# Rounding the last FFN's fp8 weights on ScalarE and VectorE, in five operations per piece, with none on GpSimd

## The chip, the cores and the metric

The kernel runs on the 8 cores of one Trainium2 chip, each core with its own 4 of 32 batch rows (256 tokens of 256 channels) and all the weights. A core has a matmul engine (TensorE, PE in the profile), a vector engine (VectorE, DVE), an activation engine (ScalarE, ACT), GpSimd (POOL), and SyncE (SP), which here issues the DMAs. They run side by side, each through its own list of instructions in order, and wait for one another through semaphores. The metric is the time on the device in microseconds (us) of the slowest core.

## The reference, cut to what matters

Two layers, each of an attention and an FFN, with a residual behind each. The last FFN's three weights are rounded to float8_e4m3fn and back to float32, and multiplied as such:

```python
x = x + jnp.tanh(g_xattn[0]) * _L0_xattn_ref(_layernorm(x), ctx_512, ctx_512, ...)
x = x + jnp.tanh(g_ffn[0]) * _L0_ffn_ref(_layernorm(x), ...)      # 8 experts, top 2
x = x + jnp.tanh(g_xattn[1]) * _L1_xattn_ref(_layernorm(x), ctx_512, ...)
x = x + jnp.tanh(g_ffn[1]) * _L1_ffn_ref(_layernorm(x), ...)

def _L1_ffn_ref(x, gate_w, up_w, down_w, gate_scale, up_scale, down_scale):
    def _quantized_matmul(x, w, scale):
        wq = w.astype(jnp.float8_e4m3fn).astype(x.dtype)
        return jnp.einsum('bsi,io->bso', x, wq) * scale
    gate = jax.nn.silu(_quantized_matmul(x, gate_w, gate_scale))
    up = _quantized_matmul(x, up_w, up_scale)
    return _quantized_matmul(gate * up, down_w, down_scale)
```

The rounding is done in fp32 arithmetic: adding a number of the right size to a weight and taking it away again leaves the weight with four significant bits; a last step turns what lies beyond fp8's range into not-a-number, as the reference has it.

## The kernel before, in words

Tokens lie on the 128 partitions in two tiles (t = 0, 1). The order of work on each engine is the order in which its block of the program is written, and nothing else sets it; semaphores hold an instruction until its inputs are there. Weights come by DMAs from SyncE's queue, in the written order; the three FFN weights lie in `ffn_raw`, 128 x 1536 numbers each, long before they are used.

The stages, by TensorE's lines: attention of layer 0 (to L1050), the router (L1156), the loop over 8 experts (gate and up, L1171, with weights split by ScalarE and GpSimd into a high and a low half; second product, L1182), with folds of layer 1's weights in between (L1094, L1104), then layer 1: query matmuls (L1207), scores (L1216), transposed probabilities (L1223), context (L1228), projection (L1235), 16 `keep_busy` matmuls on zeros (L1117), the transposes of the normalised y (L1111), 3 more `keep_busy`, and the last FFN: gate and up (L1283), down (L1289). VectorE makes the products behind each expert's gate and up (L682), mixes the experts into `x_res` (L689), subtracts for the low halves (L598, L748), adds the residuals (L753) and does the layer norms: statistics (L499, L505), the variance (L510), seven tiny steps for the reciprocal root (L115 to L121) and the normalised y (L515; L717 where the root comes later).

Each FFN weight is rounded in three pieces of 128x512, nine in all. Per piece there are two steps for the unit (`fp8_unit`: mask out the exponent, L140; clamp and scale, L141) and four for the rounding (`fp8_round`: add, subtract, the overflow term, sum; L147, L149, L151, L152):

- VectorE does all six steps of the gate's first two pieces and the two unit steps of all others (`gate_step`, `unit_step`): 20 of these steps stand in the loop of the experts, four in each of experts 1 to 5, between products and mixes; four behind it and two between the first score maxima.
- GpSimd does the four rounding steps of the six up and down pieces and of the gate's third, 28 operations, behind its work on the expert weights (L444) and the key blocks (L467). In the fourth piece it turns aside for four pieces of layer 1's softmax (`shift1`, L354, and `normalise`, L360). Its last piece ends shortly before the last FFN begins.

TensorE waits for GpSimd's count (`s_q8`) ahead of L1283: six pieces, and the seventh for the last columns of the gate.

## Time and profile before

| | us |
|---|---|
| median of 3 runs | 135.83 (135.42 to 135.85) |
| profiled execution | 135.72 |
| its span, slowest core (core 0) | 133.8 |
| spans of all cores | 131.7 to 133.8 |

| engine, core 0 | busy us | share of the span |
|---|---|---|
| TensorE, matmul | 119.6 | 89% |
| VectorE | 96.6 | 72% |
| GpSimd | 74.6 | 56% |
| ScalarE | 54.0 | 40% |

The span runs from the first to the last instruction of a core; the profiled execution's time is that of the whole launch on the device, with what lies around the spans. Busy shares are means over stages with different limits: a busy TensorE may be on time or run at a lower clock, and an engine with much idle time may still be the one that is waited for. So the chain of waits and the timelines are read stage by stage.

### The profile page before, as it was taken

The numbers are of one execution on the slowest core, as the hardware profiler recorded it, in microseconds if no ns is written. First come the engines' busy times: TensorE is split into PE (matmuls) and PEld (weight loads), VectorE is DVE, ScalarE is ACT, GpSimd is POOL, SyncE is SP. The second block draws the span as 40 slices with busy tenths as digits, with TensorE's granted clock in tenths as the row PEclk, the third lists the DMA queues.
The fourth block names the chain that finished last, engine by engine and source line by source line (L and its number), as shares of the span: only waits on it lengthen the run. The fifth ranks groups of instructions, "written<-read, shape, count | busy, mean of one in ns | idle before, by whom it ended". The sixth has DMA issues, their size and how long they took to land.

```text
span 133.8 us, 2315 instructions; the slowest of 8 cores (131.7 to 133.8 us)
## 1 busy us (share of the span) xinstructions
PE 119.6 (89%) x863; PEld 99.1 (74%) x863; DVE 96.6 (72%) x225; ACT 54.0 (40%) x104; POOL 74.6 (56%) x77
## 2 busy tenths in 40 slices
PE   6869999999899999999999949699979999579970
PEld 2265878787699999999999939398935596159970
DVE  0779395446975339997999995897899944952861
ACT  3173455354656145244221330442695840023820
POOL 4668000051607999275999999840289999900010
PEclk9985699999999999999999999999999999968986
DMA  3999999999999570660998200000000000000002
GB/s 92 239 336 291 326 322 349 342 335 321 354 333 326 201 239 12 223 219 16 213 239 311 107 0 0 2 5 0 0 0 5 0 0 0 0 0 0 5 0 78
DMA packets 4891, 19.54 MB, mean 146 GB/s; under 512 B 528, under 2 KB 1168, under 8 KB 4240
## 3 DMA queue, kind: packets, MB, share of 16 engines
q1 hardware_dynamic: 4880, 19.40, 46.1%
q8 instruction: 7, 0.11, 0.3%
q14 instruction: 4, 0.03, 0.1%
HBM read 19.13 MB, written 0.26 MB: 145 GB/s over the span
## 4 chain that ended last, share of the span: by engine, by line
PE 70%; DVE 19%; DMA 5%; issue 3%; ACT 1%; SPq 1%
PE bank L1171 17%; PE bank L1182 11%; PE bank L1283 5%; PE bank L1207 5%; DMA early_inputs<-in_early 5%; PE bank L1235 4%; PE bank L1094 4%; PE bank L1036 3%; PE bank L1117 2%; PE bank L1289 2%; PE bank L1004 2%; PE bank L1228 2%; PE bank L1018 2%; DVE prob_sum L739 2%; DVE probs L360 2%
## 5 line engine op out<-in xcount | busy, mean ns | idle before, releaser
L444 POOL TENSOR_TENSOR expert_lo<-expert_raw,expert_hi 128x512 fp32r<-128x512 f32 x16 | 21.7, 1382 | 27.9 <-ACT expert_hi L867 20.1
L1182 PE MATMUL bank<-expert_raw,layer_weights 128*128 128x256 f32 x64 | 15.4, 383 | 1.8 <-issue 1.8
L1171 PE MATMUL bank<-yT_hi,expert_hi 128*128 128x256 f32 x64 | 14.1, 302 | 0.0
L1182 PEld LDWEIGHTS bank<-expert_raw,layer_weights 128*128 128x128 f32 x64 | 11.6, 190 | 3.4 <-issue 2.1
L1117 PE MATMUL bank<-zeros_bf 128*128 128x512 bf16 x35 | 11.8, 498 | 1.3 <-POOL zeros_bf L413 1.3
L1171 PE MATMUL bank<-yT_hi,expert_lo 128*128 128x256 f32 x64 | 12.8, 281 | 0.0
L1171 PE MATMUL bank<-yT_lo,expert_hi 128*128 128x256 f32 x64 | 12.8, 281 | 0.0
L867 ACT ACTIVATE expert_hi<-expert_raw 128x1024 fp32r<-128x1024 f32 x8 | 8.5, 1058 | 8.6 <-DMA expert_raw<-in_experts 8.6
L907 ACT ACTIVATE q_cos_sin<-bank 128x256 f32<-128x256 f32 x16 | 5.9, 380 | 13.7 <-PE bank L1171 13.6
L1171 PEld LDWEIGHTS bank<-yT_hi,expert_hi 128*128 128x128 f32 x64 | 10.2, 189 | 0.3
L682 DVE TENSOR_TENSOR layer_weights<-q_cos_sin,bank 128x256 f32<-128x256 f32 x16 | 6.4, 411 | 4.8 <-ACT q_cos_sin L907 4.8
L1171 PEld LDWEIGHTS bank<-yT_lo,expert_hi 128*128 128x128 f32 x64 | 9.8, 188 | 0.0
L1171 PEld LDWEIGHTS bank<-yT_hi,expert_lo 128*128 128x128 f32 x64 | 9.8, 188 | 0.0
L815 ACT ACTIVATE yT_hi<-bank 128x256 fp32r<-128x256 f32 x6 | 2.2, 384 | 17.6 <-PE bank L1111 17.6
L689 DVE SCALAR_TENSOR_TENSOR x_res<-bank,comb,x_res 128x256 f32<-128x256 f32 x16 | 7.0, 474 | 2.9 <-PE bank L1182 2.9
L1117 PEld LDWEIGHTS bank<-zeros_bf 128*128 128x128 bf16 x35 | 4.1, 121 | 6.7 <-issue 3.6
L491 POOL TENSOR_TENSOR y<-y,x_res 128x256 f32<-128x256 f32 x1 | 0.7, 724 | 12.7 <-DVE y L801 12.7
L1094 PEld LDWEIGHTS bank<-a1T_a,layer_weights 128*128 128x128 f32 x64 | 7.6, 192 | 0.1
L1094 PE MATMUL bank<-a1T_a,layer_weights 128*128 128x64 f32 x64 | 7.6, 271 | 0.0
L1235 PE MATMUL bank<-layer_folded 128*128 128x256 f32 x48 | 6.3, 291 | 0.0
L1235 PEld LDWEIGHTS bank<-layer_folded 128*128 128x128 f32 x48 | 5.9, 192 | 0.5 <-issue 0.5
L354 POOL TENSOR_TENSOR probs<-probs,score_max 128x512 f32<-128x512 f32 x2 | 2.1, 1044 | 7.4 <-ACT probs L954 7.4
(188 smaller groups left out, 299.6 us busy)
## 6 DMA issues: line engine op xcount, KB each, us to landing
expert_raw<-in_experts SPq DMA_DIRECT2D x8, 512.0 KB, 12.0
layer_weights<-in_layer SPq DMA_DIRECT2D x2, 1536.0 KB, 14.1
layer_weights<-in_layer SPq DMA_DIRECT2D x1, 2560.0 KB, 13.6
ffn_raw<-in_ffn SPq DMA_DIRECT2D x3, 768.0 KB, 21.0
layer_weights<-in_layer SPq DMA_DIRECT2D x2, 1024.0 KB, 18.6
expert_raw<-in_experts SPq DMA_DIRECT2D x8, 256.0 KB, 9.8
next_inputs<-in_next SPq DMA_DIRECT2D x1, 528.0 KB, 12.7
kv_in<-in_kv SPq DMA_DIRECT2D x1, 512.0 KB, 23.3
```

Source lines behind the costliest of these rows:

```text
L444: G.tensor_tensor(wlo[:, e % RING, cols], raw[:, e % RING, cols], whi[:, e % RING, cols].bitcast(FP32), ALU.subtract).then_inc(s_wl, 1)
L682: V.tensor_tensor(act_[:, e % 2, f], gl[:, f], ps_u[e % 2][f], ALU.mult).then_inc(s_ac, 1)
L689: V.scalar_tensor_tensor(x[:, t], ps_d[e % 2][:, t], comb[:, t, e:e + 1], x[:, t], ALU.mult, ALU.add).then_inc(s_mix, 1)
L867: A.activation(whi[:, e % RING], raw[:, e % RING, EPARTS[0]], ACT.Copy).then_inc(s_wh, 1)
L907: A.activation(gl[:, f], ps_g[e % 2][f], ACT.Gelu).then_inc(s_gl, 1)
L1094: last = mm(ps_fold[i][:, n * DCTX:(n + 1) * DCTX], wq[:, h, c * P:(c + 1) * P], a2[:, h // 2, (h % 2) * DCTX:(h % 2 + 1) * DCTX], start=T ...
L1117: mm(bank[bank_i][:], zeros[:, 0:P], zeros[:], start=True, stop=True)
L1171: last = mm(dst, ww[:, c, o:o + P], yy[:, c], start=(j + c == 0), stop=(j == 2 and c == CT - 1))
L1182: last = mm(ps_d[e % 2][:, t], act_[:, e % 2, f, t * P:(t + 1) * P], w[:, f], start=(f == 0), stop=(f == 1))
L1207: last = mm(ps_qt[i][:, (q % 2) * TOK:(q % 2 + 1) * TOK], w[:, c, q * P:(q + 1) * P], yy[:, c], start=(j + c == 0), stop=(j == 2 and c == ...
L1235: last = mm(ps_y1[t], cc[:, t, q], w[:, q], start=(j + q == 0), stop=(j == 2 and q == NP - 1))
L1283: last = mm(ps_gu[f % NGU][k], w[:, c * FI + f * P:c * FI + (f + 1) * P], yy[:, c], start=(j + c == 0), stop=(j == 1 and c == CT - 1))
```

## The change

The nine pieces are rounded by ScalarE and VectorE together, in five operations: ScalarE spreads a piece (absolute value times a constant, into a buffer `f8c`), VectorE takes the weight away from the larger of that and a least value (`excess`, into `f8t`), VectorE takes the excess away from the same larger number (`rounded`), ScalarE makes the overflow term from the result (`overflow`, into `f8c`), and VectorE adds zero times that to the result (`fp8`, into `ffn_w`). There are two pairs of buffers, used in turn, one in `q_blockdiag` and one in `k_repeated`; ScalarE spreads a piece when the piece two before it is finished. Pieces 0 to 5 (gate and up) run in the loop of the experts, piece 6 behind it and pieces 7 and 8 ahead of, between and behind the last residuals. GpSimd keeps only the softmax pieces. TensorE waits for six pieces ahead of L1283 and for the down pieces inside L1289's loop, and one `keep_busy` matmul of the 16 goes.

```diff
+F8_SPREAD, F8_LEAST = 2.0 ** 20 - 2.0 ** 10, 1.5 * 2.0 ** 14
...
-GATE_STEPS = 14
-WARM = 12, 4, 16, 3
+PIECES = 9
+WARM = 12, 4, 15, 3
...
-def fp8_unit(vector, step, w, unit):
-    if step == 0:
-        return vector.tensor_scalar(unit.bitcast(I32), w.bitcast(I32), 0x7F800000, None, ALU.bitwise_and)
-    return vector.tensor_scalar(unit, unit, 2.0 ** -6, 1.5 * 2.0 ** 20, ALU.max, ALU.mult)
-def fp8_round(eng, step, q, w, unit, t):
-    if step == 0:
-        return eng.tensor_tensor(t, w, unit, ALU.add)
-    if step == 1:
-        return eng.tensor_tensor(t, t, unit, ALU.subtract)
-    if step == 2:
-        return eng.tensor_scalar(unit, t, OVERFLOW, 0.0, ALU.mult, ALU.mult)
-    return eng.tensor_tensor(q, t, unit, ALU.add)
...
-            for j in (1, 2):
-                for i in range(3):
-                    piece = slice(i * FP, (i + 1) * FP)
-                    n = 3 * (j - 1) + i
-                    pool.wait_ge(s_unit, n + 1)
-                    for step in range(4):
-                        chain(fp8_round(G, step, ffw[:, j, piece], ffr[:, j, piece], punit[n], prounded))
-                        if n == 3 and step == 2:
-                            shift1(G, pool, 1, 0)
-                            normalise(G, pool, 0, 0)
-                            shift1(G, pool, 1, 1)
-                            normalise(G, pool, 1, 0)
-                    pool.sem_inc(s_q8, 1)
-            piece = slice(2 * FP, 3 * FP)
-            pool.wait_ge(s_fp8, GATE_STEPS)
-            for step in range(4):
-                chain(fp8_round(G, step, ffw[:, 0, piece], ffr[:, 0, piece], unit, prounded))
-            pool.sem_inc(s_q8, 1)
+            shift1(G, pool, 1, 0)
+            normalise(G, pool, 0, 0)
+            shift1(G, pool, 1, 1)
+            normalise(G, pool, 1, 0)
...
+            def excess(n):
+                dve.wait_ge(s_fc, n + 1)
+                V.scalar_tensor_tensor(f8t[n % 2], f8c[n % 2], F8_LEAST, ffn_piece(ffr, n), ALU.max, ALU.subtract).then_inc(s_fs, 1)
+            def rounded(n):
+                dve.wait_ge(s_fs, n + 1)
+                V.scalar_tensor_tensor(f8t[n % 2], f8c[n % 2], F8_LEAST, f8t[n % 2], ALU.max, ALU.subtract).then_inc(s_ft, 1)
+            def fp8(n):
+                dve.wait_ge(s_fz, n + 1)
+                V.scalar_tensor_tensor(ffn_piece(ffw, n), f8c[n % 2], 0.0, f8t[n % 2], ALU.mult, ALU.add).then_inc(s_q8, 1)
...
                 if e + 1 < NE:
                     product_e(e + 1, 0)
-                    if 1 <= e <= 5:
-                        gate_step(2 * e - 2)
+                    if e:
+                        excess(e - 1)
                     product_e(e + 1, 1)
-                    if 1 <= e <= 5:
-                        unit_step(2 * e - 2)
+                    if e:
+                        rounded(e - 1)
                 mix(e)
-                if 1 <= e <= 5:
-                    gate_step(2 * e - 1)
-                    unit_step(2 * e - 1)
+                if 1 <= e < NE - 1:
+                    fp8(e - 1)
                 if e in FOLD_AT:
                     fold(FOLD_AT[e])
...
-            for k in (10, 11):
-                gate_step(k)
-                unit_step(k)
+            excess(6)
+            rounded(6)
+            fp8(6)
...
-            dve.wait_ge(s_q8, 2)
             maximum1(0, 0)
             shift1(V, dve, 0, 0)
-            for k in range(12, GATE_STEPS):
-                gate_step(k)
...
+            for n in (7, 8):
+                excess(n)
+                rounded(n)
             residual1(0)
+            fp8(7)
             residual1(1)
...
+            fp8(8)
...
+            def spread_(n):
+                act.wait_ge(s_ff[n // 3], 16)
+                if n >= 2:
+                    act.wait_ge(s_q8, n - 1)
+                A.activation(f8c[n % 2], ffn_piece(ffr, n), ACT.Abs, scale=F8_SPREAD).then_inc(s_fc, 1)
+            def overflow(n):
+                act.wait_ge(s_ft, n + 1)
+                A.activation(f8c[n % 2], f8t[n % 2], ACT.Copy, scale=OVERFLOW).then_inc(s_fz, 1)
             gelu(0)
             fold(3)
             weights_high(3)
             for e in range(NE):
                 if e + 1 < NE:
                     gelu(e + 1)
+                if e < 6:
+                    spread_(e)
                 if e + RING < NE:
                     weights_high(e + RING)
                 if e in FOLD_AT:
                     fold(FOLD_AT[e])
+                if 1 <= e < NE - 1:
+                    overflow(e - 1)
...
+            spread_(6)
...
+            overflow(6)
             queries(3)
+            spread_(7)
...
             context_high(0)
             context_high(1)
+            spread_(8)
+            overflow(7)
             load_table(3, ACT.Silu)
+            overflow(8)
...
-                if (CT - 1) * FI + (f + 1) * P > 2 * FP:
-                    pe.wait_ge(s_q8, 7)
...
             for f in range(FT - 1):
+                pe.wait_ge(s_q8, 8 if (f + 1) * C <= 2 * FP else PIECES)
                 pe.wait_ge(s_fal, f + 1)
                 for t in range(NT):
                     ffn_down(t, f)
```

How the lists of instructions move, at three places. The names in the rows are buffers; those of the rounding are `ffn_raw`, `ffn_w`, `q_blockdiag` and `k_repeated`, and before also `a1T_a`, `probs` and `cos_sin_qw`. GpSimd's list before, at the end of its rounding (one operation, then the last two pieces; the last addition, L491, follows):

```order
L152 TENSOR_TENSOR ffn_w<-a1T_a,cos_sin_qw 128x512
L147 TENSOR_TENSOR a1T_a<-ffn_raw,a1T_a 128x512
L149 TENSOR_TENSOR a1T_a<-a1T_a 128x512
L151 TENSOR_SCALAR a1T_a<-a1T_a 128x512
L152 TENSOR_TENSOR ffn_w<-a1T_a 128x512
L147 TENSOR_TENSOR a1T_a<-ffn_raw,q_blockdiag 128x512
L149 TENSOR_TENSOR a1T_a<-a1T_a,q_blockdiag 128x512
L151 TENSOR_SCALAR q_blockdiag<-a1T_a 128x512
L152 TENSOR_TENSOR ffn_w<-a1T_a,q_blockdiag 128x512
```

And now, from the key blocks to the end:

```order
L450 TENSOR_TENSOR kv_blockdiag<-kv_in 64x4x64 x4
L333 TENSOR_TENSOR probs<-probs,score_max 128x512
L339 TENSOR_TENSOR probs<-probs,sum_recip 128x512
L333 TENSOR_TENSOR probs<-probs,score_max 128x512
L339 TENSOR_TENSOR probs<-probs,sum_recip 128x512
L459 TENSOR_TENSOR y<-y,x_res 128x256
```

The rounding is gone from GpSimd's list; the last addition (L491, now L459) follows on the softmax pieces. VectorE's list before, from the last weight folds to the last norm:

```order
L598 TENSOR_TENSOR layer_folded<-bank,layer_folded 128x512 x4
L748 TENSOR_TENSOR layer_folded<-bank,layer_folded 128x8x64 x4
L753 SCALAR_TENSOR_TENSOR x_res<-bank,tanh_gates,x_res 128x256
L499 BN_STATS bn_stats<-x_res 128x6
L753 SCALAR_TENSOR_TENSOR x_res<-bank,tanh_gates,x_res 128x256
L499 BN_STATS bn_stats<-x_res 128x6
L505 BN_AGGR mean_var<-bn_stats 128x2 x2
L510 TENSOR_SCALAR variances<-mean_var 128x2
```

And now:

```order
L566 TENSOR_TENSOR layer_folded<-bank,layer_folded 128x512 x4
L706 TENSOR_TENSOR layer_folded<-bank,layer_folded 128x8x64 x4
L571 SCALAR_TENSOR_TENSOR k_repeated<-k_repeated,ffn_raw 128x512
L576 SCALAR_TENSOR_TENSOR k_repeated<-k_repeated 128x512
L571 SCALAR_TENSOR_TENSOR q_blockdiag<-q_blockdiag,ffn_raw 128x512
L576 SCALAR_TENSOR_TENSOR q_blockdiag<-q_blockdiag 128x512
L711 SCALAR_TENSOR_TENSOR x_res<-bank,tanh_gates,x_res 128x256
L467 BN_STATS bn_stats<-x_res 128x6
L581 SCALAR_TENSOR_TENSOR ffn_w<-k_repeated 128x512
L711 SCALAR_TENSOR_TENSOR x_res<-bank,tanh_gates,x_res 128x256
L467 BN_STATS bn_stats<-x_res 128x6
L473 BN_AGGR mean_var<-bn_stats 128x2 x2
```

Five operations of pieces 7 and 8 now stand ahead of the second residual (L753, now L711), four of them ahead of the first. VectorE's list in the loop before, one expert (its two products L682, its mix L689):

```order
L682 TENSOR_TENSOR layer_weights<-q_cos_sin,bank 128x256
L147 TENSOR_TENSOR q_blockdiag<-ffn_raw,q_blockdiag 128x512
L682 TENSOR_TENSOR layer_weights<-q_cos_sin,bank 128x256
L140 TENSOR_SCALAR probs<-ffn_raw 128x512
L689 SCALAR_TENSOR_TENSOR x_res<-bank,comb,x_res 128x256 x2
L149 TENSOR_TENSOR q_blockdiag<-q_blockdiag 128x512
L141 TENSOR_SCALAR probs<-probs 128x512
```

And now, in the same place of the next expert:

```order
L641 TENSOR_TENSOR layer_weights<-q_cos_sin,bank 128x256
L571 SCALAR_TENSOR_TENSOR k_repeated<-k_repeated,ffn_raw 128x512
L641 TENSOR_TENSOR layer_weights<-q_cos_sin,bank 128x256
L576 SCALAR_TENSOR_TENSOR k_repeated<-k_repeated 128x512
L648 SCALAR_TENSOR_TENSOR x_res<-bank,comb,x_res 128x256 x2
L581 SCALAR_TENSOR_TENSOR ffn_w<-k_repeated 128x512
```

Four rounding steps became three per expert: excess (L571), rounded (L576) and fp8 (L581) on the piece of the expert before.

## Rows read from the trace of the kernel before

**Rows 1.** The page's first line: span and cores.

```profile
span 133.8 us, 2315 instructions; the slowest of 8 cores (131.7 to 133.8 us)
```

**Rows 2.** Cores: span and mean granted TensorE clock.

```profile
core 5: 133.3 us, clock 0.948
```

**Rows 3.** Chain of waits, core 0: start us, length us, engine or cause, line.

```profile
76.20 1.73 PE bank L1182 x8
...
101.11 1.81 DVE probs L360
...
106.29 5.76 PE bank L1235 x48
...
112.08 0.49 DVE x_res L753
...
113.34 0.58 DVE variances L510
...
114.15 1.12 DVE rsqrt_steps L117
...
115.48 0.55 DVE rsqrt_steps L121 x2
...
116.06 1.26 DVE rsqrt_steps L121
...
119.11 1.28 PE bank L1117 x3
120.39 6.21 PE bank L1283 x48
```

**Rows 4.** Timeline, TensorE, 78 to 134: start, length, line; idle before in brackets.

```profile
79.68 1.97 PE L1182 MATMUL bank<-expert_raw,layer_weights 128*128 128x256 f32 x8 [1.75 <-issue]
...
85.35 0.44 PE L1111 MATMUL bank<-early_inputs,y 128*128 128x128 f32 x2 [0.60 <-DVE y L717]
...
102.96 0.66 PE L1223 MATMUL bank<-early_inputs,probs 128*128 128x128 f32 x4 [0.15 <-DVE probs L360]
...
111.88 3.63 PE L1117 MATMUL bank<-zeros_bf 128*128 128x512 bf16 x16
118.00 1.11 PE L1111 MATMUL bank<-early_inputs,y 128*128 128x128 f32 x4 [2.50 <-DVE y L515]
```

**Rows 5.** Timeline, VectorE, 45 to 134 us.

```profile
78.84 0.74 DVE L682 TENSOR_TENSOR layer_weights<-q_cos_sin,bank 128x256 f32<-128x256 f32 x2
...
109.20 0.48 DVE L753 SCALAR_TENSOR_TENSOR x_res<-bank,tanh_gates,x_res 128x256 f32<-128x256 f32 x1 [1.51 <-PE bank L1235]
```

**Rows 6.** Timeline, VectorE, 8 to 36 us, the router's norm.

```profile
32.71 0.16 DVE L117 TENSOR_TENSOR rsqrt_steps<-variances,rstd 128x4 f32<-128x4 f32 x1
...
33.10 0.23 DVE L121 SCALAR_TENSOR_TENSOR rsqrt_steps<-rsqrt_steps 128x4 f32<-128x4 f32 x2
```

**Rows 7.** Timeline, GpSimd, 30 to 134 us.

```profile
34.58 2.50 POOL L444 TENSOR_TENSOR expert_lo<-expert_raw,expert_hi 128x512 fp32r<-128x512 f32 x2 [3.88 <-DVE y L515]
...
112.61 1.27 POOL L147 TENSOR_TENSOR a1T_a<-ffn_raw,q_blockdiag 128x512 f32<-128x512 f32 x1 [0.18 <-POOL ffn_w L152]
...
116.03 1.26 POOL L152 TENSOR_TENSOR ffn_w<-a1T_a,q_blockdiag 128x512 fp32r<-128x512 f32 x1
```

**Rows 8.** Stretches, core 0: length, busy by engine, granted clock, DMA.

```profile
77.00:80.00 3.00, 1.25 (x7) 0.80 (x6) 3.00 (x6) 1.12 (x2) 2.83 (x3) 1.00 0.00 0
118.00:119.00 1.00, 1.00 (x5) 0.89 (x6) 0.27 (x1) 0.28 (x1) 0.00 (x0) 0.52 0.00 0
```

**Rows 9.** Timeline, VectorE, 8 to 36 us, two SBUF inputs.

```profile
9.26 0.47 DVE L556 SCALAR_TENSOR_TENSOR q_cos_sin<-x_rotated,mean_var,cos_sin_qw 128x256 f32<-128x256 f32 x1
9.77 0.69 DVE L558 TENSOR_TENSOR probs<-q_cos_sin 128x512 f32<-128x512 f32 x1
```

**Rows 10.** The page's groups: busy us, mean ns, idle before.

```profile
L867 ACT ACTIVATE expert_hi<-expert_raw 128x1024 fp32r<-128x1024 f32 x8 | 8.5, 1058 | 8.6 <-DMA expert_raw<-in_experts 8.6
```

**Rows 11.** Chain of waits, core 5.

```profile
78.88 0.31 issue
```

32 lines of the change are left out of this document (6 added, 26 removed).

## The prediction

> **What bounds the kernel now.** I read the spans first: core 0 is the slowest with 133.8 us [rows 1], and core 5 comes close with 133.3 us [rows 2]. The profiled execution took 135.72 us, so 1.92 us lie outside the slowest span; the median of the runs shown is 135.83 us, 0.1 us above this execution. Next the chain of waits [rows 3]: in the expert loop, up to 77.93 us, it is TensorE's own matmul work, one expert after another (the last part of each takes 1.73 us), so whatever ScalarE, VectorE or GpSimd do beside it is free as long as it keeps up. Three places behind that are not TensorE's work, and the fp8 rounding stands beside each of them.
>
> The first is the end of the expert loop. TensorE's timeline shows it idle for 1.75 us before the last expert's second product at 79.68 [rows 4]. "issue" is named as the reason, but VectorE's timeline has the two products of gate and up for that expert at 78.84, ending 79.58, just before TensorE starts [rows 5]: VectorE was late, because 20 rounding steps are laced into its five middle experts. A little later TensorE waits 0.60 us for the second y tile.
>
> The second is one wait of 0.15 us at 102.96 for VectorE's normalisation, which took 1.81 us for a 128x512 piece [rows 3, 4].
>
> The third and largest is the last layer norm, from 112.08 to TensorE's transposes at 118.00. Four of its tiny operations, on 128x2 numbers, take 0.58, 1.12, 0.55 (two) and 1.26 us [rows 3]. The same lines on 128x4 numbers at 32.71 and 33.10, where GpSimd was idle for 3.88 us, take 0.16 and, two together, 0.23 us [rows 6, 7]. GpSimd's rounding of the last piece runs from 112.61 through 117.29 [rows 7], over exactly these. TensorE finishes its 16 keep-busy matmuls and idles for 2.50 us [rows 4]; after this idle the granted clock of the microsecond from 118 is 0.52, the lower of its two levels (1.2 GHz), while it was 1.00 across the idle of 1.75 us [rows 8]. So the transposes, the three keep-busy matmuls and the first FFN matmuls run slow as well.
>
> **The change part by part.**
>
> *GpSimd's rounding goes.* All 28 operations leave (7 pieces of 4); what stays after the expert weights are its two shifts, two normalisations and the last addition. On core 0 this is worth, at the third place, (0.58 - 0.16) + (1.12 - 0.16) + (0.55 - 0.23) + (1.26 - 0.16) = 2.80 us, the slow row less the clean one each time. TensorE then has y at 118.00 - 2.80 = 115.20, and its keep-busy matmuls, now 15, end at 111.88 + 15 x 3.63 / 16 = 115.28 [rows 4]. There is no idle left in which the clock could fall, so the four transposes cost 2 x 0.44 instead of 1.11 us and the three keep-busy matmuls 3 x 3.63 / 16 = 0.68 instead of 1.28 us: 0.83 us. The 48 gate and up matmuls take 6.21 us; 48 of the same size at full clock took 5.76 us at 106.29: 0.45 us [rows 3, 4]. At the second place TensorE loses its wait of 0.15 us and no more, since it is next held by its own matmuls.
>
> *VectorE's and ScalarE's new operations.* Each of nine pieces now takes ScalarE two passes over 128x512 (spread, overflow) and VectorE three (excess, rounded, fp8), handed to and fro. None of these forms is in the trace. ScalarE takes 1058 ns for 128x1024 from SBUF [rows 10]; a pass over half of it costs between half, 0.53, and the whole, 1.06 us; I take 0.62. For VectorE's scalar_tensor_tensor on two SBUF inputs there is 0.47 us for 128x256; a tensor_tensor of 128x512 takes 0.69 us [rows 9]. So the price lies between 0.69 us and twice the small one, 0.94 us, and if GpSimd is busy at the same time up to the 1.81 us of the normalisation. I take 0.69, 0.72 with the gap to a step that needs the one before, since the small one carries a per-partition scalar that the new ones do not.
>
> Place one, the loop: per expert VectorE had 4 rounding steps and gets 3, and once the last expert weights are split and the key blocks written, GpSimd no longer runs beside them, so VectorE is back in time at the last experts. The idle before the last second product goes, and with it the slow start, 1.97 against 1.73 us = 0.24 us, and the wait of 0.60 us for y, because TensorE's fold matmuls stand before those transposes and are now the later ones [rows 3, 4]. In the last expert but one VectorE needs product, excess, product, rounded, two mixes and fp8, with one ScalarE pass between; it must be free when the last second product ends, 77.93 + 1.73 = 79.66; mixing ends near 78.8, fp8 near 79.5. That is on time by 0.2 us. If the cover is gone, the cost is what lies beyond these 0.2 us.
>
> Place three, before the residual: excess and rounded of pieces 7 and 8 are put between the last context difference and the first residual, fp8 of piece 7 between the two residuals. The residual of the second tile, its statistics and the whole norm are queued behind them. In the run before VectorE idled 1.51 us before the first residual at 109.20, so it was done at 107.69 [rows 5]. Its normalisation gets shorter by 1.81 - 0.69 = 1.12 us, so it is done between 106.57 and 107.54 (the latter if its inputs come only the 0.15 us earlier). Four steps, the residual with its statistics (0.48 us, and I take as much again) and one step more make 5 x 0.72 + 0.96 = 4.56 us: free between 111.1 and 112.1, wanted at 112.08 - 0.15 = 111.93. So nothing is lost to 0.2 us; I take nothing. At 0.94 a step it is 1.3 us late.
>
> The Trainium skill speaks against this: "Vector Engine (DVE) Microarchitecture Reference", section "Points that are easy to get wrong", says that this kind of operation with two SBUF sources that are not bf16 runs at half throughput. The trace does not agree at 128x256: 0.47 us with two fp32 SBUF inputs [rows 9], hardly more than half of the 0.69 us of the tensor_tensor of twice the size. By the rule the sum would be that of the second rival below.
>
> *The remaining edits cost nothing.* ScalarE's passes fall into its waits for DMA and TensorE; its table loads stay four. Piece 6's fp8 stands before the first score maximum and may delay it by 0.7 us, but two gate steps that stood behind it are gone, and the next maximum waits for TensorE anyway. Piece 8's fp8 stands behind the last y difference, two microseconds before the first FFN product. TensorE's new waits are for pieces done earlier.
>
> **The sum.** The slowest core will change: core 5 idled only 0.31 us where core 0 idled 1.75 [rows 11]. Core 0: 1.75 + 0.24 + 0.60 + 0.15 + 2.80 + 0.83 + 0.45 = 6.82 us, span 127.0. Core 5, with the other terms taken over: 5.38 us, span 127.9. The slowest span plus 1.92 us outside gives 129.8 us.
>
> **The rivals.**
>
> *The clock falls all the same.* If a short idle before the transposes stays and is enough, 0.83 + 0.45 us are not gained: 131.1 us. For it speaks the 0.52 after 2.50 us, against it the 1.00 across 1.75 us [rows 8]. Chance 0.10.
>
> *The new VectorE operations run at half rate.* Each then takes 0.16 + 2 x (0.69 - 0.16) = 1.22 us, 0.53 more. At the loop's end 3 x 0.53 - 0.2 = 1.4 us, before the residual 5 x 0.53 = 2.6 us, and an idle that lets the clock fall, 1.3 us: 135.1 us. Only the row at 128x256 speaks against it. Chance 0.08.
>
> *The same place decides on the other side.* If a step costs 1.81 us, as the normalisation does, each is 1.12 us dearer: 3.2 + 5.6 + 1.3 us, 139.9 us, slower than before. The break-even is (135.83 - 129.8 - 1.3) / 8 = 0.59 us above 0.69, at 1.28 us a step. For it: all three steps have two SBUF inputs, like the normalisation. Against it: GpSimd is idle at both deciding places. Chance 0.05.
>
> *GpSimd was not the cause of the slow tiny operations,* and the change frees an engine that held nobody: 2.80 + 0.83 + 0.45 stay, 133.9 us. Against it: the clean rows. Chance 0.05.
>
> **How the numbers follow.** My forecast has 0.72, with a range of its own of 129.0 to 130.9 (the 1.3 us of the dearer step above, a few tenths below for the early clock, which differs from core to core). The range from 128.5 to 132.2 takes in the clock rival and leaves out the other three, 0.18. About 0.3% is what a measurement can tell here, 0.4 us. Faster: 0.72 + 0.10 + 0.05 and 0.05 of the half-rate case, 0.92; same: 0.02 of that case; slower: 0.05 and its last 0.01.
>
> **What would show it.** In the profile after: TensorE without idle before the last second product; the tiny operations of the last norm at 0.16 us; a granted clock of 1.00 from 112 us to the end of the gate and up matmuls; the new VectorE rows at about 0.69 us for 128x512; the second residual released by TensorE, not by fp8 of piece 7. The forecast is wrong if the excess and rounded rows are above 1 us where GpSimd is idle, or if the keep-busy matmuls are again followed by an idle of over 1.75 us.

## The result, and the profile after

The changed kernel takes 129.74 us (median of 10 runs, 129.17 to 130.47) where the kernel before took 135.78 us (median of 10 runs). The ratio is 0.9565, with a 95% interval from 0.9534 to 0.9595. The profiled execution took 129.62 us, of which 127.4 us are the span of the slowest core, now core 7.

The page of after: its first line, which answers to [rows 1], the busy times of the engines, and the granted clock in 40 slices:

```profile
span 127.4 us, 2304 instructions; the slowest of 8 cores (125.6 to 127.4 us)
...
PE 116.1 (91%) x862; PEld 97.7 (77%) x862; DVE 89.3 (70%) x226; ACT 63.7 (50%) x122; POOL 43.8 (34%) x49
...
PEclk9975699999999999999999999999999999999999
```

From core 0 before to core 7 now, GpSimd went from 74.6 to 43.8 us busy, ScalarE from 54.0 to 63.7, VectorE from 96.6 to 89.3. The clock row has no fall behind its fifth slice.

The chain of waits of after, core 7, from the last projection on (start us, length us, what). It answers to the end of [rows 3]:

```profile
103.93 5.75 PE bank L1217 x48
109.68 3.25 PE bank L1099 x15
112.93 0.73 PE bank L1093 x4
113.66 0.65 PE bank L1099 x3
114.31 5.84 PE bank L1263 x48
```

Between the projection and the transposes the chain of before went over VectorE's norm; now it stays on TensorE: 15 keep-busy products, then the transposes at once, at 0.73 us. The gate and up products take 5.84 us instead of 6.21.

VectorE's timeline of after, core 7 (start, length, line, form; idle before and its releaser in brackets), first the end of the expert loop, then the stretch around the second residual and the last norm, which answers to [rows 5, 6]:

```profile
77.69 0.68 DVE L576 SCALAR_TENSOR_TENSOR k_repeated<-k_repeated 128x512 f32<-128x512 f32 x1
78.66 0.88 DVE L648 SCALAR_TENSOR_TENSOR x_res<-bank,comb,x_res 128x256 f32<-128x256 f32 x2 [0.29 <-PE bank L1164]
...
80.39 0.88 DVE L648 SCALAR_TENSOR_TENSOR x_res<-bank,comb,x_res 128x256 f32<-128x256 f32 x2 [0.26 <-PE bank L1164]
...
108.72 0.68 DVE L581 SCALAR_TENSOR_TENSOR ffn_w<-k_repeated 128x512 fp32r<-128x512 f32 x1
109.72 0.48 DVE L711 SCALAR_TENSOR_TENSOR x_res<-bank,tanh_gates,x_res 128x256 f32<-128x256 f32 x1 [0.32 <-PE bank L1217]
...
111.18 0.17 DVE L116 TENSOR_SCALAR rstd<-variances 128x2 int32<-128x2 int32 x1
111.38 0.16 DVE L118 TENSOR_TENSOR rsqrt_steps<-variances,rstd 128x2 f32<-128x2 f32 x1
```

In these two places the rounding steps (L571, L576, L581) cost 0.68 to 0.69 us, the price of the nearest row [rows 9]. Earlier in the loop, where GpSimd still splits expert weights, they take up to 1.43 us on this core and up to 1.80 us on core 0. In both places shown VectorE waits for TensorE, by 0.26 to 0.32 us; the tiny operations are at 0.16 to 0.17 us.

To see where the time came from, one core is followed through both traces. TensorE's timeline of core 5, before: first expert product, first query matmul, first projection matmul, last transposes, first gate and up matmuls, down matmuls.

```profile
38.02 0.48 PE L1171 MATMUL bank<-yT_hi,expert_hi 128*128 128x256 f32 x2
...
85.86 0.72 PE L1207 MATMUL bank<-yT_hi,layer_folded 128*128 128x256 f32 x4 [0.56 <-ACT yT_hi L815]
...
105.24 6.30 PE L1235 MATMUL bank<-layer_folded 128*128 128x256 f32 x48
...
117.52 0.90 PE L1111 MATMUL bank<-early_inputs,y 128*128 128x128 f32 x4 [2.51 <-DVE y L515]
...
119.14 1.42 PE L1283 MATMUL bank<-yT_hi,ffn_w 128*128 128x256 f32 x4
...
126.04 3.30 PE L1289 MATMUL bank<-ffn_w,expert_hi 128*128 128x256 f32 x24
```

The same six of after:

```profile
36.40 0.48 PE L1153 MATMUL bank<-yT_hi,expert_hi 128*128 128x256 f32 x2
...
82.94 0.71 PE L1189 MATMUL bank<-yT_hi,layer_folded 128*128 128x256 f32 x4 [0.62 <-ACT yT_hi L775]
...
102.00 6.31 PE L1217 MATMUL bank<-layer_folded 128*128 128x256 f32 x48
...
111.54 0.76 PE L1093 MATMUL bank<-early_inputs,y 128*128 128x128 f32 x4
...
112.87 0.72 PE L1263 MATMUL bank<-yT_hi,ffn_w 128*128 128x256 f32 x4
...
118.63 3.04 PE L1269 MATMUL bank<-ffn_w,expert_hi 128*128 128x256 f32 x24
```

| stretch, core 5 | before, us | after, us | gained | forecast |
|---|---|---|---|---|
| expert loop to the query matmuls | 47.84 | 46.54 | 1.30 | 0.31 + 0.24 + 0.60 = 1.15 |
| query matmuls to the projection | 19.38 | 19.06 | 0.32 | 0.15 |
| projection to the last transposes | 12.28 | 9.54 | 2.74 | 2.80 |
| last transposes to the down matmuls | 8.52 | 7.09 | 1.43 | 0.83 + 0.45 = 1.28 |
| down matmuls to the end of the span (133.3, 125.6) | 7.26 | 6.97 | 0.29 | 0 |
| sum | 95.28 | 89.20 | 6.08 | 5.38 |

The other cores gain in the same stretches: 1.29 to 2.74 us in the first (2.74 on core 0, which had idled 1.75 us), 0.31 to 0.33 in the second, 2.74 to 2.76 in the third and 1.30 to 1.52 in the fourth.

### The profile page after: what moved, and what is told of

The parts are those of the page before. It is cut to its first block, busy times and chain, and to the rows that moved or that the text cites. A ratio compares the mean times of both kernels' runs of the same rounds, so it can differ in the third digit from the quotient of the medians.

```text
span 127.4 us, 2304 instructions; the slowest of 8 cores (125.6 to 127.4 us)
## 1 busy us (share of the span) xinstructions
PE 116.1 (91%) x862; PEld 97.7 (77%) x862; DVE 89.3 (70%) x226; ACT 63.7 (50%) x122; POOL 43.8 (34%) x49
## 4 chain that ended last, share of the span: by engine, by line
PE 76%; DVE 9%; DMA 6%; issue 2%; ACT 2%; POOL 1%; SPq 1%
PE bank L1153 18%; PE bank L1164 11%; DMA early_inputs<-in_early 6%; PE bank L1076 5%; PE bank L1189 5%; PE bank L1263 5%; PE bank L1217 5%; PE bank L1099 4%; PE bank L986 3%; PE bank L1210 3%; PE bank L1018 3%; PE bank L1269 2%; PE bank L1032 2%; PE bank L1009 2%; DVE prob_sum L697 1%
## 5 line engine op out<-in xcount | busy, mean ns | idle before, releaser
L427 POOL TENSOR_TENSOR expert_lo<-expert_raw,expert_hi 128x512 fp32r<-128x512 f32 x16 | 22.4, 1425 | 27.1 <-ACT expert_hi L827 19.3
L1099 PE MATMUL bank<-zeros_bf 128*128 128x512 bf16 x34 | 10.4, 464 | 1.3 <-POOL zeros_bf L396 1.3
L459 POOL TENSOR_TENSOR y<-y,x_res 128x256 f32<-128x256 f32 x1 | 0.7, 722 | 24.2 <-DVE y L761 24.2
L986 PE MATMUL bank<-pair_rstd,k_repeated 128*128 128x64 f32 x16 | 3.7, 424 | 3.4 <-DMA early_inputs<-in_early 3.4
L986 PEld LDWEIGHTS bank<-pair_rstd,k_repeated 128*128 128x128 f32 x16 | 3.5, 330 | 3.9 <-DMA early_inputs<-in_early 3.9
L581 DVE SCALAR_TENSOR_TENSOR ffn_w<-q_blockdiag 128x512 fp32r<-128x512 f32 x5 | 3.8, 764 | 3.6 <-ACT q_blockdiag L879 3.6
```

Of the source, the lines that this page charges most:

```text
L427: G.tensor_tensor(wlo[:, e % RING, cols], raw[:, e % RING, cols], whi[:, e % RING, cols].bitcast(FP32), ALU.subtract).then_inc(s_wl, 1)
L986: last = mm(ps_k[t][:, g], krep[:, t, g].rearrange("p b n d -> p (b n d)"), epair[:, t], start=True, stop=True)
L1099: mm(bank[bank_i][:], zeros[:, 0:P], zeros[:], start=True, stop=True)
```

## The experiments

My theory had two parts. GpSimd's rounding held up VectorE's small operations in the last norm, and the idle that this gave TensorE cost it the clock. And VectorE, late at the end of the expert loop, gave TensorE another idle there. The rivals were that GpSimd was not the cause, that the clock cost nothing, that only one of the two places mattered, and that the new steps sit in their windows with more or less room than I thought. Twelve kernels tell these apart, run in three groups with the kernel before beside each. It took 135.75 us beside the first group (GpSimd reading, GpSimd writing, fewer keep-busy products, the excess step twice), 136.57 beside the second (before without GpSimd's last piece, before without gate steps, sixteen operations, the normalisation on VectorE) and 135.67 beside the third (the other four). So the kernels of the second group are read by their ratio.

### GpSimd put back beside the last norm, reading

```diff
+            def extra(n):
+
+                a, b = (kvin[:, i].rearrange("p j b n -> p (j b n)") for i in range(2))
+                for _ in range(n):
+                    chain(G.tensor_tensor(a, a, b, ALU.add))
+
+            pool.wait_ge(s_y1, NT)
+            extra(4)
```

> The changed kernel, and on GpSimd four two-input operations of 128 x 512 (their operands a buffer that nobody uses any more, so the result is unchanged), released when the first of the last projection's bank pairs is whole, so that they run beside the last layer norm, as the rounding of the last weight piece did in the kernel before. Theory A, GpSimd's two-input work holds up VectorE's small operations there: the four to five small operations of the last norm go from 0.16 to 0.23 us each to 0.6 to 1.3 us, the norm is 2 to 3 us longer, TensorE idles in front of the last transposes, its granted clock falls there, and the time is 129.7 + 2.8 (operations) + 1.3 (clock) = about 133.8 us. Rival B, GpSimd was not the cause (the norm is shorter because of something else in the change): 129.7 us, the small operations stay at 0.16 us. Rival C, the operations slow down but the clock holds: about 132.5 us.

Measured: 134.28 us, ratio 0.9888 [0.9846, 0.993]. VectorE's, GpSimd's and TensorE's timelines of core 6:

```profile
111.76 1.21 DVE L116 TENSOR_SCALAR rstd<-variances 128x2 int32<-128x2 int32 x1
113.00 0.16 DVE L118 TENSOR_TENSOR rsqrt_steps<-variances,rstd 128x2 f32<-128x2 f32 x1
113.19 1.11 DVE L120 TENSOR_TENSOR rsqrt_steps<-rsqrt_steps,rstd 128x2 f32<-128x2 f32 x1
114.34 1.31 DVE L122 SCALAR_TENSOR_TENSOR rsqrt_steps<-rsqrt_steps 128x2 f32<-128x2 f32 x2
...
110.33 5.30 POOL L462 TENSOR_TENSOR kv_in<-kv_in 128x512 f32<-128x512 f32 x4 [10.62 <-PE bank L1226]
...
116.55 1.11 PE L1102 MATMUL bank<-early_inputs,y 128*128 128x128 f32 x4 [3.04 <-DVE y L492]
```

Three operations wait, about one for each GpSimd operation that runs beside them, and the picture of [rows 3] is back with nothing else of the old kernel: slow operations, idle TensorE, transposes at 1.11 us. Theory A; the 4.5 us that it costs are 0.5 more than was summed. GpSimd as a bystander is out. The clock is less regular than the theory had it: TensorE idled 3.03 to 3.04 us on all eight cores, but on cores 0, 4 and 7 the granted clock stayed at 1.00 behind it, and their gate and up products took 5.84 us.

### GpSimd put back beside the last norm, writing only

```diff
+            pool.wait_ge(s_y1, NT)
+            for _ in range(6):
+                chain(G.memset(kvin[:], 0.0))
```

> The changed kernel, and on GpSimd six memsets of 128 x 1024 of a buffer that nobody uses any more (the result is unchanged), at the same place as the four two-input operations of the run with GpSimd reads: GpSimd is as busy beside the last layer norm but only writes. The Trainium skill, page 'SBUF — State Buffer', section 'Who interferes with whom', says that a VectorE operation with two inputs from SBUF contends with a GpSimd operation that reads SBUF, not with one that only writes. Theory A, what GpSimd reads blocks VectorE: 129.7 us, small operations at 0.16 to 0.23 us. Rival B, any GpSimd work blocks it: 132 to 134 us, small operations at 0.6 us and more.

Measured: 133.31 us (four runs, 132.9 to 133.44) beside 135.75 us. VectorE's and GpSimd's timelines of core 2:

```profile
110.90 0.74 DVE L482 TENSOR_SCALAR variances<-mean_var 128x2 f32<-128x2 f32 x1
111.67 0.97 DVE L116 TENSOR_SCALAR rstd<-variances 128x2 int32<-128x2 int32 x1
112.68 0.16 DVE L118 TENSOR_TENSOR rsqrt_steps<-variances,rstd 128x2 f32<-128x2 f32 x1
...
113.73 2.09 DVE L487 TENSOR_SCALAR y<-x_res,mean_var,rstd 128x256 f32<-128x256 f32 x2
...
109.66 6.02 POOL L460 MEMSET kv_in<- 128x1024 f32 x6 [10.61 <-PE bank L1221]
```

Theory A fell by its number, and Rival B does not hold either: all the operations with two tensor inputs run at full speed amid the memsets, and the tensor_scalar operations, with one, wait, the two y operations 1 us each instead of 0.37. The statistics (BATCH_NORM_STATS2 and BATCH_NORM_AGGREGATE) have one input too and do not wait: 0.43 and, two together, 0.25 us amid the memsets, as in the changed kernel. All eight cores show the same pattern. So a new theory: the form of VectorE's operation decides. The next run tests it.

### The same memsets, the y operations with two inputs

```diff
-                    V.tensor_scalar(y[:, t], x[:, t], mv[:, t, 0:1], rr[:, 0, t:t + 1], ALU.subtract, ALU.mult)...
+                    V.scalar_tensor_tensor(y[:, t], x[:, t], mv[:, t, 0:1], rr[:, 0, t:t + 1].broadcast_to([P, C]), ALU.subtract, ALU.mult)...
```

> The changed kernel with the same six memsets of GpSimd beside the last layer norm as in the run with GpSimd writes (133.3 us), and with the last norm's two normalising operations written with two tensor inputs (scalar_tensor_tensor, the reciprocal standard deviation broadcast along the row) in place of one (tensor_scalar): the same values. In the run with GpSimd writes those two took 2.09 us together and the five two-input operations ahead of them 0.16 us or so each, on all cores. Theory A, it is the form of VectorE's operation that decides whether a write-only GpSimd operation holds it up: the two take about 0.45 us each and the norm is 1.2 us shorter, about 132.1 us. Rival B, it is the time at which they came (the last memsets): they stay at 1.0 us each, about 133.3 us. The Trainium skill, page 'SBUF — State Buffer', section 'Who interferes with whom', names tensor_scalar among the forms that take the shared port pair in a two-port mode, and has two-input operations contend with GpSimd's reads alone; by it Theory A.

Measured: 130.61 us, ratio 0.9649 [0.9601, 0.9697]. VectorE's and TensorE's timelines of core 2:

```profile
113.55 0.88 DVE L490 SCALAR_TENSOR_TENSOR y<-x_res,mean_var,rstd 128x256 f32<-128x256 f32 x2
...
114.08 0.84 PE L1100 MATMUL bank<-early_inputs,y 128*128 128x128 f32 x4 [1.43 <-DVE y L490]
```

With GpSimd writing beside it as before, y takes 0.88 us instead of 2.09. Theory A, and 1.5 us better than its number, because TensorE's idle shrank to 1.43 us and the granted clock stayed at 1.00 behind it; the 1.2 us of y and the clock, which costs 1.5 us in the next run, make up the 2.7 us between the two.

### Fewer keep-busy products

```diff
-WARM = 12, 4, 15, 3
+WARM = 12, 4, 3, 3
```

> The changed kernel with 3 instead of 15 keep-busy products of TensorE in front of the last transposes (they compute nothing that is used): some 2.7 us of idle TensorE beside the last layer norm, whose length stays. Theory A, the second part of the gain was the clock, kept up by a TensorE without idle time: granted clock about 0.5 in the transposes and into the gate and up products, and 129.7 + 0.83 + 0.45 = about 131.0 us. Rival B, the clock cost nothing: 129.7 us. Rival C, the clock stays down for longer than in the kernel before: over 132 us.

Measured: 131.24 us, ratio 0.9716 [0.9628, 0.9804]. The norm keeps its length. TensorE's timeline and the chain of core 5:

```profile
112.41 0.77 PE L1093 MATMUL bank<-early_inputs,y 128*128 128x128 f32 x4 [2.57 <-DVE y L483]
...
113.92 7.21 PE bank L1263 x48
```

Theory A in its sum, 1.5 us for 1.3 us, but not in its place: the transposes still ran at 0.77 us, and the gate and up products paid nearly all of it, 7.21 against 5.84 us. Core 7 of the kernel before had paid as late as that, with 7.20 us. And not on every core: cores 1, 2, 4 and 7 idled the same 2.56 to 2.57 us and took 5.83 to 5.84 us for these products. The time is set by the slowest core, one of those on which the clock fell.

### The excess step of two pieces done twice

```diff
             for n in (7, 8):
                 excess(n)
+                V.scalar_tensor_tensor(f8t[n % 2], f8c[n % 2], F8_LEAST, ffn_piece(ffr, n), ALU.max, ALU.subtract)...
                 rounded(n)
```

> The changed kernel, with the excess step of the last two weight pieces done twice (same values, 2 x 0.69 us more on VectorE between the last context and the second residual addition). In the changed kernel VectorE waited 0.32 us for TensorE there. Theory A, the window is full: 1.38 - 0.32 = 1.06 us later, about 130.8 us if the keep-busy products still bridge most of it, and up to 132 if TensorE's idle of about 1 us costs the clock. Rival B, the work is hidden by the last projection: 129.7 us.

Measured: 130.74 us, ratio 0.9654 [0.9586, 0.9721]: 1.00 us for the expected 1.06. The second residual is no longer held by TensorE, and TensorE idles (VectorE's and TensorE's timelines of core 2):

```profile
111.30 0.48 DVE L712 SCALAR_TENSOR_TENSOR x_res<-bank,tanh_gates,x_res 128x256 f32<-128x256 f32 x1
...
114.48 0.76 PE L1097 MATMUL bank<-early_inputs,y 128*128 128x128 f32 x4 [1.01 <-DVE y L484]
```

So the window of the residual is full to 0.32 us, and what goes beyond it was paid nearly in full; the clock stayed at 1.00 across this idle.

### The kernel before without GpSimd's last piece

```diff
             pool.wait_ge(s_fp8, GATE_STEPS)
-            for step in range(4):
-                chain(fp8_round(G, step, ffw[:, 0, piece], ffr[:, 0, piece], unit, prounded))
+            pool.wait_ge(s_plain, 1)
...
+            for i in (2,):
+                A.activation(ffw[:, 0, i * FP:(i + 1) * FP], ffr[:, 0, i * FP:(i + 1) * FP], ACT.Copy).then_inc(s_plain, 1)
```

> The kernel before without GpSimd's four rounding operations on the last weight piece: this third of the gate weights is taken over unrounded by one copy of ScalarE in a stretch where it is idle (108 to 118 us), so the output differs a little. VectorE's steps and all else stay. Theory A, these four operations slowed the last norm and cost the clock: 2.8 us for the small operations, 0.83 + 0.45 us of clock and some 0.2 at their start: 135.8 - 4.2 = about 131.6 us, small operations at 0.16 to 0.23 us. Rival B, GpSimd's rounding is not what slows the norm: 135.5 to 135.8 us. Rival C, the operations get fast but the clock still falls: about 133 us.

Measured: 133.53 us, ratio 0.9809 [0.9772, 0.9847]. VectorE's and TensorE's timelines of core 7, the slowest with 131.5 us:

```profile
115.93 0.16 DVE L117 TENSOR_TENSOR rsqrt_steps<-variances,rstd 128x2 f32<-128x2 f32 x1
...
76.16 1.97 PE L1185 MATMUL bank<-expert_raw,layer_weights 128*128 128x256 f32 x8 [0.70 <-issue]
80.92 2.79 PE L1185 MATMUL bank<-expert_raw,layer_weights 128*128 128x256 f32 x8 [2.80 <-issue]
```

The norm is as fast as in the changed kernel, and TensorE no longer idles before its transposes. Still only 2.6 us of 4.2 came (1.9% of 135.78). The rest was taken by the other place: the idle at the end of the expert loop is different on each core, from none on cores 2 and 4 to 3.5 us on core 7, and the slowest core sets the time. On core 7 the granted clock then fell as well, to 0.50 from 82 to 85 us, so that the product behind the idle took 2.79 us; from the first expert product to the query matmuls this core needed 52.52 us, the others 47.20 to 49.21. Between the two profiled executions the median over the cores' spans went from 132.85 to 129.05 us, by 3.8 us, near what was expected.

### The kernel before without VectorE's gate steps

```diff
             def gate_step(k):
...
+                if k < 12:
+                    return
...
+            for i in (0, 1):
+                A.activation(ffw[:, 0, i * FP:(i + 1) * FP], ffr[:, 0, i * FP:(i + 1) * FP], ACT.Copy).then_inc(s_plain, 1)
```

> The kernel before without VectorE's twelve steps on the first two thirds of the gate weights, which ran among the last experts and behind the loop; ScalarE copies these two pieces as they are while it is idle late in the program, so the output differs a little. GpSimd's rounding of the other seven pieces stays, and so does its contention. Theory A, VectorE's steps made it late at the end of the expert loop: TensorE's idle in front of the last second product (0.31 us on the slowest core, 1.75 us on another) goes, and no more: 135.8 - 0.3 to 0.5 = about 135.3 us. Rival B, VectorE is late there because GpSimd slows it: the idle stays, 135.6 to 135.8 us. Rival C, GpSimd's work is now earlier, so that it ends before the last norm: 131 to 133 us.

Measured: 134.22 us, ratio 0.9854 [0.9817, 0.9891], 2.0 us. No core has an idle before the last second product any more, as Theory A says; its size was wrong, since I had taken the 0.31 us of one core, and the slowest core of the profiled execution of before had 1.75 [rows 4]. From the first expert product to the query matmuls core 0 is 2.20 us faster (49.28 to 47.08), the others 0.34 to 1.13 us. The last norm is as slow as before (its TensorE idle is 2.50 to 2.52 us). Behind this idle the granted clock stayed at 1.00 on cores 0, 3 and 5, where it had fallen on all cores of before; no run shows why, so not all of the 2.0 us need be the edit's. GpSimd's rounding was still running beside the end of the loop: with fewer steps VectorE is on time in spite of it.

### The kernel before without both

The two edits above together, and no gate step at all.

> The kernel before with both parts left out: no step of VectorE on the gate weights, and no rounding operation of GpSimd on their last third; ScalarE copies these three pieces as they are where it is idle, so the output differs a little. GpSimd's rounding of the other six pieces stays. Theory A, the two losses are separate and their sizes on the cores add up: the idle in front of the last second product gone on all cores and the last norm at full speed and full clock, which leaves the wait for y (0.6 us) and the slow softmax multiplication, about 1 us behind the changed kernel: 130.5 to 131 us. Rival B, the losses overlap, so that the two together bring no more than the better one alone (133.5 us): 133 us or more. Rival C, GpSimd now rounds earlier and lands on other work: 132 us.

Measured: 130.14 us, ratio 0.9607 [0.9554, 0.966]. Theory A, 0.4 us below its range. The two places account for 3.9% of the change's 4.3%; what is left lies within the two intervals. The profile has a remainder where Theory A left one: from the first expert product to the query matmuls 46.64 to 47.64 us (46.5 on every core of the changed kernel), from there to the projection 19.36 to 19.87 (19.06).

### GpSimd put back beside the end of the loop, sixteen operations, then six

```diff
+            extra(16)     # then 6: two-input operations on the spent buffer kvin
             shift1(G, pool, 1, 0)
```

`extra` is the function of the run with GpSimd reading; `kvin` appears as `kv_in` in the rows.

> The changed kernel with sixteen two-input operations of 128 x 512 on GpSimd (on a buffer that nobody uses any more, the result is unchanged) behind the key blocks, some 21 us that fall beside the end of the expert loop, where the kernel before had GpSimd's rounding. The softmax work that GpSimd does behind them is late only if they end after about 92 us. Theory A, GpSimd's contention, not the number of VectorE's steps, made VectorE late at the end of the loop: the scalar_tensor_tensor steps there take 0.9 to 1.8 us instead of 0.69, TensorE idles in front of the last second product, 129.7 + 1.5 = about 131.2 us (up to 132.2). Rival B, the number of steps decided: 129.7 to 130.0 us, and no idle there.

Measured: 135.04 us, ratio 0.9919 [0.988, 0.9959], 4.8 us above the changed kernel by the two ratios. Neither theory gave that. VectorE's and TensorE's timelines of core 0:

```profile
78.37 1.43 DVE L584 SCALAR_TENSOR_TENSOR k_repeated<-k_repeated 128x512 f32<-128x512 f32 x1
...
83.37 2.08 DVE L683 TENSOR_SCALAR y<-x_res,mean_var 128x256 f32<-128x256 f32 x2
...
96.92 2.73 PE L1206 MATMUL bank<-kv_blockdiag,k_blockdiag 128*64 128x128 f32 x32 [2.26 <-ACT k_blockdiag L914]
```

The steps of the loop were slowed to 1.43 and up to 1.74 us, but no core idled before the last second product. The operations ran until 95.17 us, longer than I had reckoned, and what they cost lies behind the loop: the y operations of the second norm, and ScalarE's and VectorE's work ahead of the scores. The run with six operations, which end with the loop, takes these away.

> As the run with sixteen GpSimd operations beside the end of the expert loop (135.0 us), but with six of them, some 9 us, so that GpSimd is done about when the loop ends and before the second layer norm. The result is unchanged. Theory A, those 5.3 us came from what lay behind the loop (the norm's two operations at 1.04 us instead of 0.31, its small ones at up to 1.2, the first scores), and the loop itself bears the contention within its margin of some 0.26 us: 129.7 to 130.3 us, no idle of TensorE in front of the last second product. Rival B, the contention in the loop costs by itself: over 130.5 us.

Measured: 129.98 us, ratio 0.9602 [0.9542, 0.9661]. Theory A. VectorE's timeline of core 7, a step in the last expert's stretch and the last two mixes of the experts:

```profile
78.44 1.42 DVE L584 SCALAR_TENSOR_TENSOR k_repeated<-k_repeated 128x512 f32<-128x512 f32 x1
79.78 0.86 DVE L656 SCALAR_TENSOR_TENSOR x_res<-bank,comb,x_res 128x256 f32<-128x256 f32 x2
...
81.47 0.86 DVE L656 SCALAR_TENSOR_TENSOR x_res<-bank,comb,x_res 128x256 f32<-128x256 f32 x2
```

The waits of 0.29 and 0.26 us in front of the mixes are gone: the contention eats the margin and a little more. No core idles in front of the last second product, but on six cores TensorE waits 0.22 to 0.52 us for the next y, and the stretch to the query matmuls is 0.3 to 0.8 us longer there; the time, 129.98 us, cannot be told from the changed kernel's. With the run without gate steps this narrows the end of the loop down: contention alone does not make TensorE idle in front of that product (these two runs), nor does GpSimd's rounding without VectorE's gate steps; in the kernel before they came together. Whether the gate steps without GpSimd beside them would make VectorE late was not run. The trace of before suggests that both were needed: on core 5 the last three steps in front of the two products (L140, L149, L141) took 1.16, 1.03 and 1.51 us; at 89 to 90 us, with GpSimd idle, steps of these forms (L140, L152, L141) took 0.42, 0.69 and 0.42. The difference, 2.2 us by this estimate, is more than any core of before idled there.

### Two tries to beat the changed kernel

```diff
-            normalise(G, pool, 1, 0)
...
             normalise(V, dve, 0, 1)
+            normalise(V, dve, 1, 0)
```

> The changed kernel with the third of the second attention's four normalisations, a multiplication of 128 x 512, moved from GpSimd to VectorE, where a step of this form takes 0.69 us and on GpSimd 1.49 us. In the changed kernel GpSimd's stood on the chain of waits that ended last. Theory A, the chain gets shorter by what GpSimd was late: 0.2 to 0.8 us, 129.0 to 129.5 us. Rival B, VectorE does it later than GpSimd did, since its own steps stand ahead of it: 129.7 to 130.2 us.

Measured: 129.66 us, ratio 0.9496 [0.9463, 0.9528] beside a kernel before that ran at 136.57 there.

```diff
             probsT_(0, 0)
-            fold(11)
             probsT_(0, 1)
+            fold(11)
```

> The kernel with the third normalisation on VectorE (129.66 us, no gain over the changed kernel), in which the chain of waits went on over ScalarE: a fold copy of 0.49 us stood between the two copies of the transposed probabilities. Here that fold copy stands behind the second of them. Theory A, the context product starts 0.4 to 0.5 us earlier and the end with it: about 129.2 us. Rival B, the fold copy is then late for the projection that needs it, or TensorE is bound by its own queue there: 129.6 us.

Measured: 129.47 us, ratio 0.9536 [0.9493, 0.958]. The interval of the second try overlaps that of the changed kernel. The ratio of the first lies below it, but beside a slower kernel before; its time is that of the changed kernel, 129.74 us, within 0.1 us, and the profile shows no gain. The first context product (L1210) starts 8.27 to 8.28 us after the last scores product (L1198) on every core of both tries and of the changed kernel (92.06 to 100.33 us on core 4 of the second try, 91.42 to 99.70 on core 7 of the changed kernel). The chain there now goes over VectorE's softmax sums and its normalisation of the second half, which neither edit made earlier. No gain, as Rival B had it both times.

## Why the prediction was right, and where its terms were off

**The last norm** (forecast 2.80 us): 2.74 on core 5. VectorE's part, from the second residual to the start of y, went from 5.48 (111.58 to 117.06) to 2.72 us (108.36 to 111.08). It was GpSimd's rounding, shown from both sides, by the run that puts two-input work back and the one that takes it out of the kernel before.

**The clock** (forecast 0.83 + 0.45 us): 1.43. The term was undersized by 0.15. Core 0, whose rows the sum used, gained 1.36 itself: its transposes now take 0.73 us where the sum had 0.88. The rest differs by core: the gate and up products of before took 6.49 us on core 5 and 7.20 on core 7, against 6.21 on core 0. The run with fewer keep-busy products measured the clock alone at 1.5 us, on the cores on which it fell.

**The end of the loop** (forecast 0.31 + 0.24 + 0.60 on core 5, 1.75 instead of 0.31 on core 0): 1.30 on core 5, 2.74 on core 0, and no idle on any core. On core 5, 0.56 lie in front of and in the last second product, as forecast (0.55), and 0.74 behind it. The forecast put the wait for y down to a late VectorE, and that was not the reason: VectorE had waited 1.32 us for TensorE just before (L689 at 81.19 on core 5). Its two y operations took 1.63 us beside GpSimd's rounding (L717 at 83.17) and now take 0.62 (L675 at 81.01); in the kernel before without both, where GpSimd still rounds there, the wait stayed on seven cores. The forecast margin of 0.2 us was measured as 0.26 to 0.29. The reason that I gave in reading the profile for the idle, the 20 steps laced into the loop, is at most half of it: the steps were needed, and the part on the change named GpSimd beside them, which the trace bears out and no run separates.

**The softmax** (forecast 0.15 us): 0.32. VectorE's normalisation is at 0.69 us as forecast. All of the gain lies where it was forecast, between the third and the last transposes of the probabilities: they start 1.78 us apart on core 5 of before (100.69, 102.47), 1.47 now (97.82, 99.29). The wait of 0.15 us is gone, and the transposes now start 0.17 us before the end that the profile gives for the product ahead of them, an overlap that the sum left out.

**The window before the second residual** (forecast nothing to 0.2 us lost, nothing taken): 0.32 us to spare, 1.00 us lost when 1.38 us of work are added.

**Not in the sum**: 0.29 us between the down matmuls and the end, of which 0.23 are the down matmuls in the chain of core 5, 2.88 against 2.65 us. The granted clock of core 5 was 0.92 and then 0.81 in these microseconds of before (126 to 129 us), between its two levels, and is 1.00 now; why it fell there no run shows.

**From the sum to the time.** The sum was short by 0.70 us on core 5, and that the time was met within 0.1 us is luck: two other figures moved. Core 5 began its expert loop at 36.40 instead of 38.02 us and ended as the fastest core with 125.6 us; the slowest is core 7, which began at 37.77, and its span is 0.5 us below the forecast 127.9. Outside the slowest span lie 2.2 us instead of 1.92. Which core starts early changes from execution to execution, in part with the early clock (core 5 from 8 to 16 us: 0.60 and 0.55 before, 0.80 and 0.78 now), so a forecast of one core's span was good to a microsecond or two only. The rows of two cores (span, mean granted clock):

```profile
core 5: 125.6 us, clock 0.986
...
core 7: 127.4 us, clock 0.973
```

**The rivals.** Half rate is out: 0.68 to 0.69 us for 128x512 with two fp32 inputs from SBUF, where that rival needed 1.22. The rule of the Trainium skill's page "Vector Engine (DVE) Microarchitecture Reference", section "Points that are easy to get wrong", does not hold for this form here. The price of the slower rival was real: beside a GpSimd that reads, steps took up to 1.80 us in the changed kernel's own loop (core 0) and 1.76 in the run with sixteen operations; its condition, GpSimd busy at the two deciding places, did not come about. The clock rival had no idle to work on. GpSimd as a bystander was refuted twice.

## What to carry to other kernels

A tiny VectorE operation that takes many times its usual duration is a sign to look at what GpSimd does at the same moment; moving that work off GpSimd, or to another moment, can be worth more than the work itself. Price an idle that differs from core to core on the slowest core, and expect that removing another loss lets it come forward. Where an engine's queue has room of a few tenths of a microsecond, expect to pay for what is added beyond it (here 1.00 of 1.06 us).

## What the runs showed that I had not expected

Beside GpSimd's memsets, VectorE's tensor_scalar operations waited for the end of a memset (0.74, 0.97 and twice about 1.0 us), and those with two tensor inputs ran at 0.16 us; the same y written with two inputs took 0.88 us for two instead of 2.09. Beside GpSimd's two-input operations both forms waited (1.21 and 1.11 us), though not each time: L118 ran at 0.16 us between them. The Trainium skill, "SBUF — State Buffer", section "Who interferes with whom", says both things: a VectorE operation with two inputs from SBUF contends with a GpSimd operation that reads SBUF, and tensor_scalar can run in a two-port mode, which contends with GpSimd. The rows agree with both; my expectation for the first memset run had used only the first.

The granted clock fell to about 0.50 behind idles of TensorE of 2.50 to 2.52 us on all cores of before ([rows 4, 8]), and stayed at 1.00 across 1.01 and 1.43 us here and 1.75 in the loop of the kernel before. In between, the length of the idle did not decide. Behind 2.56 us (fewer keep-busy products) the clock fell on four cores of eight, behind 3.04 us (GpSimd reading) on five, behind 2.0 us and, after two transposes, up to 0.6 us more (GpSimd writing) on four; on the others it stayed at 1.00. What sets the cores apart no run tests. In the run with fewer keep-busy products it was, on core 5, still 1.00 while the transposes ran and fell after them (stretches of core 5, the last row of core 1: length, busy time of the engines with their counts, granted clock as the third number from the end):

```profile
112.00:113.00 1.00, 0.59 (x4) 0.47 (x5) 0.68 (x2) 0.12 (x1) 0.00 (x0) 1.00 0.00 0
...
114.00:115.00 1.00, 1.00 (x6) 1.00 (x6) 0.65 (x2) 0.00 (x0) 0.00 (x0) 0.50 0.00 0
...
114.00:115.00 1.00, 1.00 (x10) 1.00 (x10) 0.69 (x2) 0.00 (x1) 0.00 (x0) 1.00 0.00 0
```

0.50 is the 1.2 GHz level and 1.00 the 2.4 GHz level. So the bill for such an idle can come in a later stage than the one that stands behind it, or not come at all; with eight cores and the slowest one setting the time, some core paid it in each of these runs.
